# The rows of the expert tiles transposed by DMA in two 16-bit planes instead of by TensorE

### Which function is being tuned?

```python
xn = layernorm(x)                        # x: (2, 512, 512) fp32, two sequences of 512 tokens
# attention: 32 query heads, 8 key/value heads, head size 128, window of 64 tokens
q, k, v = xn @ wq.T, xn @ wk.T, xn @ wv.T
o = softmax(q @ k.T / sqrt(128), masked to j <= i and i - j < 64) @ v
att = o @ wo.T
# experts: each token goes to the best 2 of 8
_, top = top_k(xn @ W_gate + b_gate, 2)
y = relu(xn @ W_e[top] + b_e[top])       # W_e: (8, 512, 512)
ffn = mean(y over the two)
out = x + att + ffn
```

### What was edited?

The rows in DRAM are kept as two planes of 16-bit words, 512 low halves and then 512 high halves for each row; ScalarE makes the planes in the prologue, with two copies for each of the eight row tiles, and SyncE stores them from a buffer of their own. The gather brings rows of the same 2 KB. SyncE then issues a transposing DMA from `xg` to a planes buffer: for the first tile behind the value loads at the end of the pass before, for the second behind the load of `e1b`, for the third behind the load of `q0`. At the ends of steps 0, 2 and 5 ScalarE joins the two planes with two copies; later it copies the joined tile into `p_y`, and from the same tile makes `xgT_hi`. TensorE's four transposes for each tile are gone. Some waits and the place of the third gather and of the prologue's stores move with it.

```diff
+JOIN_STEP = {0: 0, 2: 1, 5: 2}
 X_STEP = {1: 0, 3: 1, 5: 2}
...
-    xn_rows = nc.dram_tensor("xn_rows", (ROWS + P, DM), fp32, kind="Internal").ap()
+    xn_rows = nc.dram_tensor("xn_rows", (ROWS + P, 2 * DM), u16, kind="Internal").ap()
...
+        planes = [sb(f"planes{i}", [P, 2 * DM], u16) for i in range(2)]
+        xgT_planes = planes[0][:, :].rearrange("p (a c) -> p a c", c=P)
...
             def xn_store(t):
-                sp.wait_ge(ln_xn, t + 1)
-                sp.dma_start(xn_rows[t * P:(t + 1) * P, :], ring[:, t % 4, :]).then_inc(xn_kept[t % 4], 16)
+                sp.wait_ge(planes_made, 2 * t + 2)
+                sp.dma_start(xn_rows[t * P:(t + 1) * P, :], planes[t % 2][:, :]).then_inc(xn_kept[t % 4], 16)
...
+            def rows_transposed(c):
+                sp.dma_start(xgT_planes, xg[:, XG_BUF[c], :].bitcast(u16), transpose=True).then_inc(xt_in, 16)
...
             def v_load(g, b):
...
+                    if b == 1 and h == 1:
+                        sp.wait_ge(xg_in[0], g * 32 + 16)
                     sp.dma_start(dst[0:W, h, 1:TB, 0, :], rows[W:P, h, 0:TB - 1, :]).then_inc(v_in[b], 16)
+                if b == 1:
+                    rows_transposed(0)
...
-                    sp.wait_ge(w_split, split_count(g, prev[-1], last) if prev else NF + g * NC)
+                    if name == "e1b":
+                        sp.wait_ge(x_joined, tile(g, 0) + 1)
+                    elif name == "q0":
+                        sp.wait_ge(x_joined, tile(g, 1) + 1)
+                    else:
+                        both = {"e1a": "e0b", "k": "o1"}.get(name)
+                        sp.wait_ge(w_split, split_count(g, both or prev[-1], last) if prev else NF + g * NC)
...
+                        if name == "e1b":
+                            rows_transposed(1)
...
+                        if name == "q0":
+                            rows_transposed(2)
...
+            def planes_of(t):
+                act.wait_ge(ln_xn, t + 1)
+                if t >= 2:
+                    act.wait_ge(xn_kept[(t - 2) % 4], 16 * ((t - 2) // 4 + 1))
+                halves = ring[:, t % 4, :].bitcast(u16).rearrange("p (n h) -> p n h", h=2)
+                for h in range(2):
+                    nc.scalar.copy(planes[t % 2][:, h * DM:(h + 1) * DM], halves[:, :, h]).then_inc(planes_made, 1)
...
+            whole = planes[1][:, :].bitcast(fp32)
+            def rows_joined(g, s, last):
+                if tile_at(JOIN_STEP, s, last) is not None:
+                    c = JOIN_STEP[s]
+                    act.wait_ge(xt_in, g * (16 * MP) + 16 * (c + 1))
+                    joined = planes[1][:, :].rearrange("p (a c h) -> p a c h", a=KC, h=2)
+                    nc.scalar.copy(joined[:, :, :, 0], xgT_planes[:, 0:KC, :]).then_inc(x_low, 1)
+                    act.wait_ge(x_low, g * MP + c + 1)
+                    if c + 1 < (ML if last else MP):
+                        buf = XG_BUF[c + 1]
+                        per = XG_BUF.count(buf)
+                        act.wait_ge(xg_in[buf], g * (16 * per) + 16 * (XG_BUF[:c + 1].count(buf) + 1))
+                    nc.scalar.copy(joined[:, :, :, 1], xgT_planes[:, KC:2 * KC, :]).then_inc(x_joined, 1)
...
             def rows_hi(g, s, last):
                 if tile_at(X_STEP, s, last) is not None:
-                    act.wait_ge(x_mm, tile(g, X_STEP[s]) + 1)
-                    nc.scalar.copy(xgT[0][:, :, :].rearrange("p k c -> p (k c)"), p_y[:, :]).then_inc(x_hi, 1)
+                    act.wait_ge(x_joined, tile(g, X_STEP[s]) + 1)
+                    nc.scalar.copy(p_y[:, :], whole)
+                    nc.scalar.copy(xgT[0][:, :, :].rearrange("p k c -> p (k c)"), whole).then_inc(x_hi, 1)
...
+                    rows_joined(g, s, last)
                     if s not in X_EARLY:
                         rows_hi(g, s, last)
...
-                    if tile_at(X_STEP, s, last) is not None:
-                        c = X_STEP[s]
-                        buf = XG_BUF[c]
-                        per = XG_BUF.count(buf)
-                        pe.wait_ge(xg_in[buf], g * (16 * per) + 16 * (XG_BUF[:c].count(buf) + 1))
-                        pe.wait_ge(y_relu, tile(g, c))
-                        for k in range(KC):
-                            ins = nc.tensor.transpose(p_y[:, k * P:(k + 1) * P], xg[:, buf, k * P:(k + 1) * P],
-                                                      ident[:, :])
-                        ins.then_inc(x_mm, 1)
```

More of the change, by code:

```diff
@@ L99, in build @@
     fp32, f32r, bf16 = mybir.dt.float32, mybir.dt.float32r, mybir.dt.bfloat16
-    u32, i32 = mybir.dt.uint32, mybir.dt.int32
+    u32, i32, u16 = mybir.dt.uint32, mybir.dt.int32, mybir.dt.uint16
     ALU = mybir.AluOpType
@@ L220, in build @@
         cleared = sem("cleared")
+        planes_made = sem("planes_made")
         ln_var, ln_sd, ln_xn = sem("ln_var"), sem("ln_sd"), sem("ln_xn")
@@ L238, in build @@
         xg_in = [sem("xg_in0"), sem("xg_in1")]
-        x_mm, x_hi, x_lo = sem("x_mm"), sem("x_hi"), sem("x_lo")
+        xt_in, x_low, x_joined = sem("xt_in"), sem("x_low"), sem("x_joined")
+        x_hi, x_lo = sem("x_hi"), sem("x_lo")
         y_mm, y_bias, y_relu = sem("y_mm"), sem("y_bias"), sem("y_relu")
@@ L326, in _ @@
             sp.wait_ge(cleared, 1)
[L327 to L331, removed]
+            sp.dma_start(xn_rows[ROWS:ROWS + P, :], y[:, :].bitcast(u16)).then_inc(pad_kept, 16)
             pre_load("q1", w_split, pre_count("v0"))
@@ L334, in _ @@
             pre_load("q0", v_split, pre_count("v3"))
[L335 to L338, removed]
+            v_store(0)
+            v_store(1)
+            xn_store(0)
+            v_store(2)
+            xn_store(1)
+            v_store(3)
             v_store(4)
             v_store(5)
+            xn_store(2)
+            xn_store(3)
+            v_store(6)
+            v_store(7)
+            xn_store(4)
+            v_store(8)
+            xn_store(5)
+            v_store(9)
             xn_store(6)
             xn_store(7)
-            for n in range(6, NV):
+            for n in range(10, NV):
                 v_store(n)
@@ L494, in gather @@
                 pool.wait_ge(y_added, 16 * (NZ - MP + 1) + g * (16 * MP) + 16 * c)
-                pool.wait_ge(x_mm, tile(g, 0) if c < 2 else tile(g, 1))
+                pool.wait_ge(x_joined, tile(g, 0) if c < 2 else tile(g, 1))
                 held()
@@ L499, in gather @@
                 held()
-                nc.gpsimd.indirect_dma_start(xg[:, XG_BUF[c], :], None, xn_rows,
+                nc.gpsimd.indirect_dma_start(xg[:, XG_BUF[c], :].bitcast(u16), None, xn_rows,
                                              bass.IndirectOffsetOnAxis(ap=idx[c][:, 0:1], axis=0)
@@ L513, in a_pass @@
                 gather(g, 1)
-                for name in ("e0a", "e0b", "o0", "o1"):
+                for name in ("e0a", "e0b"):
+                    lo(name, split_count(g, name, last))
+                if not last:
+                    gather(g, 2)
+                for name in ("o0", "o1"):
                     lo(name, split_count(g, name, last))
@@ L518, in a_pass @@
                     lo(name, split_count(g, name, last))
-                if not last:
-                    gather(g, 2)
                 if not last:
@@ L540, in _ @@
         def _(act):
-            for signal in (p_exp, pt_hi, o_hi, x_hi, y_relu):
+            for signal in (p_exp, pt_hi, o_hi, x_joined, x_hi, y_relu):
                 act.sem_inc(signal, FREE)
@@ L608, in _ @@
             v_hi_half(1)
+            planes_of(0)
             v_hi_half(2)
@@ L611, in _ @@
             x_hi_half(3)
+            planes_of(1)
             v_hi_half(3)
@@ L616, in _ @@
             hi("k", pre_arrived("k"))
+            planes_of(2)
             x_hi_half(4)
             x_hi_half(5)
+            planes_of(3)
             v_hi_half(6)
@@ L623, in _ @@
             x_hi_half(7)
+            planes_of(4)
             hi("q1", pre_arrived("q1"))
             v_hi_half(8)
+            planes_of(5)
             v_hi_half(9)
@@ L629, in _ @@
             logits_out(1)
+            planes_of(6)
+            planes_of(7)
             for n in range(10, NV):
@@ L772, in xn @@
                     dve.wait_ge(ln_t, t - 3)
-                    dve.wait_ge(xn_kept[t % 4], 16)
+                    dve.wait_ge(planes_made, 2 * (t - 3))
                 nc.vector.tensor_scalar(ring[:, t % 4, :], acc[:, t, :], mv[:, t, 0:1], rs[:, t:t + 1],
@@ L839, in _ @@
             dve.wait_ge(consts, 1)
-            for s in range(4):
-                dve.wait_ge(xn_kept[s], 16 * (T // 4))
+            dve.wait_ge(planes_made, 2 * T)
             dve.wait_ge(ln_t, T)
@@ L994, in _ @@
         def _(pe):
-            for signal in (s_mm, pt_mm, o_mm, out_mm, x_mm, y_mm):
+            for signal in (s_mm, pt_mm, o_mm, out_mm, y_mm):
                 pe.sem_inc(signal, FREE)
```

### What does the profiler show before the change?

The page is one execution under the profiler, slowest core; times in us unless marked ns, Lnnn a source line. Parts: engine busy times, 40 slices in busy tenths (PEclk is TensorE's granted clock), DMA queues, the critical chain, the costliest instruction groups (busy, mean ns, idle before and its releaser), DMA issues.

```text
span 671.6 us, 11364 instructions
## 1 busy us (share of the span) xinstructions
PE 660.2 (98%) x3584; PEld 566.1 (84%) x3584; DVE 396.6 (59%) x770; ACT 342.5 (51%) x894; POOL 304.2 (45%) x282
## 2 busy tenths in 40 slices
PE   7999999999999999999999999999999999999997
PEld 6787888888888888888888888888888888888885
DVE  5747267644676366644675367644665367645674
ACT  4241267534763367535763376535663367525652
POOL 4082155622581256622680256522680257523624
PEclk9999999999999999999999999999999999999999
DMA  8766956427370556327360646327360636327134
GB/s 285 255 263 250 229 184 174 105 37 239 101 206 3 133 175 187 90 47 241 99 198 0 154 154 190 87 47 252 95 192 0 168 140 198 80 57 252 33 84 183
DMA packets 64865, 98.56 MB, mean 147 GB/s; under 512 B 5840, under 2 KB 36560, under 8 KB 64848
## 3 DMA queue, kind: packets, MB, share of 16 engines
q1 hardware_dynamic: 59072, 83.92, 39.3%
q0 software_dynamic: 5776, 14.42, 10.4%
HBM read 77.09 MB, written 21.23 MB: 146 GB/s over the span
## 4 chain that ended last, share of the span: by engine, by line
PE 94%; DVE 2%; DMA 2%; SPq 0%; ACT 0%; issue 0%; DVEq 0%; ACTq 0%
PE p_item L1004 33%; PE p_out L1191 17%; PE p_y L1004 10%; PE p_out L1195 9%; PE p_o L1004 7%; PE p_scores L1150 5%; PE p_pt L1163 4%; PE p_item L1047 4%; PE p_scores L1152 3%; PE p_y L1176 1%; DMA v_rows<-qT_lo 1%; DMA stage<-in_wkv 1%; PE p_scores L1084 1%; DVE w_o_lo L733 0%; DVE w_e_lo L740 0%; PE p_y L1095 0%
## 5 line engine op out<-in xcount | busy, mean ns | idle before, releaser
L430 POOL TENSOR_TENSOR w_e_lo<-stage,w_e_hi 128x1024 fp32r<-128x1024 f32 x47 | 120.3, 2760 | 102.4 <-ACT w_e_hi L562 102.4
L667 ACT ACTIVATE ring<-ring,nmax 128x96 f32<-128x96 f32 x256 | 92.9, 366 | 28.2 <-DVE nmax L951 27.9
L1004 PE MATMUL p_item<-xT_hi,w_q_hi 128*128 128x512 f32 x256 | 103.5, 404 | 0.0
L1191 PE MATMUL p_out<-w_o_hi,oT_hi 128*128 128x512 f32 x256 | 102.4, 400 | 0.8 <-ACT oT_hi L686 0.8
L1191 PE MATMUL p_out<-w_o_lo,oT_hi 128*128 128x512 f32 x256 | 100.0, 391 | 0.0
L1004 PE MATMUL p_item<-xT_lo,w_q_hi 128*128 128x512 f32 x256 | 100.0, 391 | 0.0
L1004 PE MATMUL p_item<-xT_hi,w_q_lo 128*128 128x512 f32 x256 | 100.0, 391 | 0.0
L436 POOL TENSOR_TENSOR carry<-iota_e 128x1 f32<-128x1 f32 x69 | 21.2, 308 | 169.0 <-ACT y L683 158.6
L721 DVE TENSOR_TENSOR qT_lo<-p_item,qT_hi 128x512 fp32r<-128x512 f32 x64 | 43.9, 689 | 61.0 <-ACT qT_hi L572 61.0
L902 DVE TENSOR_TENSOR acc<-p_out,acc 128x512 f32<-128x512 f32 x64 | 44.1, 688 | 57.9 <-PE p_out L1195 57.9
L686 ACT CAST oT_hi<-p_o 128x512 fp32r<-128x512 f32 x64 | 37.5, 585 | 78.5 <-PE p_o L1004 78.5
(11 more groups left out here) (176 smaller groups left out, 1491.9 us busy)
## 6 DMA issues: line engine op xcount, KB each, us to landing
stage<-in_we SPq DMA_DIRECT2D x46, 512.0 KB, 4.4
stage<-in_wq SPq DMA_DIRECT2D x16, 512.0 KB, 4.7
v<-v_rows SPq DMA_DIRECT2D x32, 256.0 KB, 3.2
stage<-in_wo SPq DMA_DIRECT2D x16, 512.0 KB, 7.4
be_b<-in_be SPq DMA_DIRECT2D x23, 256.0 KB, 3.7
v_rows<-qT_hi SPq DMA_DIRECT2D x16, 256.0 KB, 2.7
v_rows<-qT_lo SPq DMA_DIRECT2D x16, 256.0 KB, 3.5
v<-v_rows SPq DMA_DIRECT2D x32, 128.0 KB, 3.3
```

What stands on the lines that cost most here:

```text
L430: nc.gpsimd.tensor_tensor(lo_ap, staged(name), F(hi_ap), ALU.subtract).then_inc(w_split, 1)
L667: e = nc.scalar.activation(pr[:, s % 2, c, :], pr[:, s % 2, c, :], ACT.Exp, bias=nmax[:, s % 2, c:c + 1], scale=1.0, accum_out=rsum[:, s % ...
L1004: ins = nc.tensor.matmul(out_ap, a, b, start=(n == 1), stop=(n == 3 * len(terms)))
L1191: nc.tensor.matmul(p_out[:, :], oT[0][:, h, :], w_o[n][:, h, :], start=(h + n == 0), stop=False)
```

### How long did it take before?

| | before |
|---|---|
| time, median of 3 runs | 672.52 us |
| the profiled execution, its own time | 673.32 us |
| the profiled execution, its span | 671.6 us |
| TensorE busy (PE) | 660.2 us, 98% |
| VectorE busy (DVE) | 396.6 us, 59% |
| ScalarE busy (ACT) | 342.5 us, 51% |
| GpSimd busy (POOL) | 304.2 us, 45% |
| chain that ended last, share of PE | 94% |
| moved by DMA | 98.56 MB, 147 GB/s |
| queue of the DMAs issued by SyncE, share of 16 engines | 39.3% |

### What did the forecast say?

TensorE, busy for 98% of the span and holding 94% of the chain that ended last, was taken to bound the kernel; 10 - 4 - 0.7 - 1, some 4.5 us less, gave 668 us, range 661 to 688 us.

### Faster or slower?

Slower: a run takes 1.2% more time than it did.

| | before | changed |
|---|---|---|
| time, median | 672.49 us | 680.91 us |
| ratio, with its 95% interval | 1 | 1.0123 (1.0101 to 1.0144) |
| the profiled execution, its own time | 673.32 us | 680.68 us |
| the profiled execution, its span | 671.6 us | 678.9 us |
| TensorE busy (PE) | 660.2 us | 655.9 us |

What follows compares the result with a forecast made beforehand.

Steps and rivals of the forecast that it cites:

- The transposes removed from TensorE: On TensorE's chain: four transposes a tile take 0.44 us, so removing them for 23 tiles gains 10.1 us.
- The expert loads come 1.8 us later: Head of a pass: the transposing DMA delays the expert loads 1.8 us, losing 0.55 us in each of seven passes, 4 us.
- The slack: Head of a pass: probabilities ready at 466.17 us, TensorE transposes them at 467.42 us, so 1.25 us of delay is free.
- ScalarE's added copies: Three copies of about 0.59 us a tile; idle time behind steps 2 and 5, little between 0 and 1; 0.1 us a pass.
- The prologue costs 1 us: Prologue: its sixteen copies and moved stores may cost 1 us.
- The way to the other side: Pass heads: DMA holding SyncE or the queue 5 us loses 3.75 us in seven passes, 688 us; slower by over 0.2%: 0.37.

### Why was the prediction wrong?

The prediction was 668 us, some 4.5 us less than before (its terms add up to 4.3 us); the kernel took 680.9 us, 8.4 us more. The main cause is what stands in front of TensorE in step 1 of each of the eight passes, between the scores of the second and of the third block, where 21.5 us were lost against a gain of 10.1 us. In the traces half of it comes from the first tile's transposing DMA, which is issued ahead of the expert loads, and half from ScalarE's two joins of that tile, which stand ahead of the next cast. With that DMA alone moved behind the loads the kernel took 0.994 of the kernel before instead of 1.012; with the joins of that tile left out as well, 0.986. So by the times the DMA's place is the greater share.

- **The transposes removed from TensorE bring 23 x 0.44 = 10.1 us.** Right. Steps 3 and 5 became 0.49 us shorter each, 15 times, and with both causes away step 1 took 4.78 us where 5.21 - 0.44 = 4.77 was due.
- **The expert loads come 1.8 us later, and of this 0.55 us is lost, in seven passes, 4 us.** The mechanism and the path were right: loads, expert casts, exponentials, probabilities, TensorE. The lateness was near too: the loads were issued 1.9 us later, and the probabilities were ready 2.0 us later. The term was mis-sized all the same. The slack was 1.08 us and not 1.25: it was taken from a row of the chain, which has TensorE at 467.42 us, where the timeline has it at 467.25. That leaves 0.9 us a pass to lose, and six passes of the kernel before with this one DMA added lost 1.0 us each, 0.2 us of it behind the wait and not in it. The term was also counted for seven passes where eight have the DMA, as the prologue issues one; and the last pass lost 3.9 us there, since its second expert load came later and the granted clock fell behind TensorE's wait of 2.1 us. In all this one DMA, put into the kernel before, cost 9.6 us, and moving it in the changed kernel gave 10.7 us of step 1 back, where 4 us had been forecast.
- **ScalarE's added copies come through with 0.1 us a pass.** This step failed. The two joins take 0.78 us each, not 0.59, and 1.5 us of them stand between two casts of query items. The next cast came 1.0 us late for VectorE, which has five operations from there to `pT_lo`, the low part of the transposed probabilities; TensorE then waited 1.0 us for `pT_lo`, which the forecast hadn't followed at all. It had looked only at the idle time of ScalarE and not at who waits for what stands behind. With these joins left out that wait went, and step 1 gave back 8.8 us in the trace, 1.1 us a pass (5.7 us by the times); with the joins kept but moved into ScalarE's idle time at the head of the pass it went too, and step 1 gave back 8.2 us.
- **The prologue costs 1 us.** Wrong in sign: the first scores came 3.15 us earlier. Part of that is luck: the first value product started at 11.5 us instead of 12.8, and it lay between 11.3 and 12.9 us in the other kernels run here; with the change's prologue the first scores came at 80.8 to 83.9 us. In the rest a wait is gone: before, ScalarE idled 4.6 us for a buffer whose values were not yet stored, and TensorE 1.5 us behind it. With the new order of the stores alone in the kernel before this wait also went, but the time was 0.998 of before with an interval that holds 1, so the order's worth in time isn't shown.
- **The way to the other side was a DMA that holds the queue for 5 us.** The side was right and the place too, but the loads were held back by 1.9 us and not 5, and the sum of two moderate costs did it. It isn't the queue either: at the head of the sixth pass the first expert cast starts 461.40 - 457.45 = 3.95 us after the issue of its load in the kernel before, and 466.53 - 462.56 = 3.97 us after it in the changed kernel. The load itself is as fast as ever (4.4 us from issue to landing in the median, before and after) and is only issued later. Moving the DMA in front of the value loads left the expert loads as late, and the time at 1.001 of before, because SyncE is one list.

The transposing DMA itself was no slower than a load. Put into the kernel before at this place, it landed 3.1 to 3.9 us after its issue, 3.3 us in the median, where a value load of the same 256 KB took 3.2 us. The Trainium skill, "Advanced Engine Details and Errata", section "X-Bar Transpose (TRN2)", states that transpose DMAs on this chip are as fast as regular ones, and the trace agrees. The median of 6.5 us in the changed kernel is that of three places: in the sixth pass the first landed after 3.4 us, and the two that stand behind loads of 512 KB after 6.5 and 8.3 us. What this DMA cost the kernel was SyncE's own time: 1.33 us to issue it, where a value load of 256 KB took 0.38 to 0.60 us.

What isn't settled: no kernel here had the DMA out of the way of the loads and the joins kept in idle time, so how much of the 10.1 us can be had with all the work done was not measured; the best with all of it done took 0.994 of the kernel before. Why the second expert load came later in the last pass stays open too: that also happened in the kernel before with only its stores reordered and no transposing DMA, where the last step 1 took 6.75 us instead of 5.2.

### What carries over to other kernels?

When work leaves the engine that bounds the kernel, follow each replacement to what stands behind it in its own list, and from there to the first operation that the bounding engine waits for; idle time in the receiving engine is worth nothing if the work lands between two links of such a chain. A DMA costs the engine that issues it time as well: put it behind the loads that something waits for. Read a slack off the timeline, where each row has its own start, and look at the first and the last pass by themselves. Two waits in one step add up, so take each away alone before the step is called understood.

### What did the runs show of the hardware?

A transposing DMA of 256 KB from SBUF to SBUF landed as soon as a load of that size, 3.3 us against 3.2 in the same kernel, but took SyncE 1.23 to 1.45 us to issue, against 0.38 to 0.60 us. Joining two 16-bit planes took ScalarE 0.78 us for 128x512 words, where its cast of 128x512 fp32 took 0.59 us.

A short wait of TensorE can cost more than itself. In the third pass of the changed kernel the wait for the probabilities was 1.56 us (1.0 us in the mean of the passes), and 1.5 us behind its end the granted clock fell: at the lower of its two levels, 1.2 GHz in place of 2.4, the products followed each other every 0.43 us instead of 0.23. The same two windows (us, busy time of the engines, granted clock PEclk, DMA share, GB/s), first in the changed kernel and then in the kernel before:

```profile
238.00:243.00 5.00, 3.44 (x22) 2.82 (x20) 1.34 (x3) 3.88 (x12) 4.71 (x2) 1.00 0.64 251
243.00:248.00 5.00, 5.00 (x18) 4.01 (x18) 3.46 (x6) 5.00 (x12) 2.98 (x5) 0.66 0.60 184
```

```profile
238.00:243.00 5.00, 5.00 (x32) 4.45 (x31) 2.50 (x6) 3.98 (x13) 3.83 (x2) 1.00 0.87 311
243.00:248.00 5.00, 5.00 (x31) 4.37 (x30) 3.27 (x7) 4.77 (x13) 3.49 (x2) 1.00 0.38 125
```

That pass's step 1 took 8.30 us where 7.02 to 7.60 was usual. It is only in some passes and some runs, and the changed kernel's four times followed its mean granted clock: 678.8 us at 1.000, 683.1 us at 0.992. In the passes of all eight traces the clock fell behind waits of 1.56, 2.08 (twice), 2.79 and 2.83 us, and behind none of 1.41 us or less. In the prologue of two kernels it fell in the same way behind TensorE's wait of 1.93 and 2.05 us for the first weights (0.66 from 13 to 18 us); in three others it stayed up behind 2.40 to 2.57 us at the same place. So the length of the wait alone does not tell.
